# Cross-attention loop: queries and probabilities turned by VectorE blocks and DRAM in place of TensorE

**Trace summary.** The page is one execution under the profiler, slowest core; times in us unless marked ns, Lnnn a source line. Parts: engine busy times, 40 slices in busy tenths (PEclk is TensorE's granted clock), DMA queues, the critical chain, the costliest instruction groups (busy, mean ns, idle before and its releaser), DMA issues. The chain is left out here.

```text
span 817.7 us, 12326 instructions
## 1 busy us (share of the span) xinstructions
PE 778.1 (95%) x4006; PEld 656.2 (80%) x4006; DVE 497.2 (61%) x1078; ACT 409.5 (50%) x1563; POOL 367.5 (45%) x331
## 2 busy tenths in 40 slices
PE   6999999999999999999999999999999789499997
PEld 5788787888888888888888888888887668378885
DVE  6675431555656556565565666565567659994636
ACT  4465234565565656656565565656555533122221
POOL 5443425353644544635635536446234569900101
PEclk9999999999999999999999999999999989799999
DMA  9532001100100101001001011010010312200101
GB/s 304 178 128 78 14 14 52 40 26 27 53 27 26 50 4 53 26 27 51 27 26 53 13 41 53 1 52 27 1 52 1 117 52 87 80 1 1 52 0 52
DMA packets 23455, 40.19 MB, mean 49 GB/s; under 512 B 3040, under 2 KB 5216, under 8 KB 23392
## 3 DMA queue, kind: packets, MB, share of 16 engines
q1 hardware_dynamic: 23392, 39.41, 15.0%
HBM read 37.30 MB, written 2.10 MB: 48 GB/s over the span
## 5 line engine op out<-in xcount | busy, mean ns | idle before, releaser
L729 ACT ACTIVATE sx<-sx,neg_max 128x128 f32<-128x128 f32 x256 | 99.7, 390 | 164.2 <-DVE neg_max L970 164.2
L461 POOL TENSOR_TENSOR q_rstd<-q_ms,neghalf 128x4 f32<-128x4 f32 x64 | 64.6, 1009 | 229.0 <-DVE q_ms L956 228.9
L974 DVE RECIPROCAL rsum<-esum 128x4 f32<-128x4 f32 x64 | 11.4, 178 | 107.7 <-ACT sx L729 107.7
L986 DVE TENSOR_TENSOR x<-x,bank 128x512 f32<-128x512 f32 x64 | 44.0, 687 | 50.5 <-PE bank L1342 50.5
L1310 PEld LDWEIGHTS bank<-k_t,q_t 128*128 128x128 f32 x512 | 67.8, 193 | 7.2 <-ACT q_t L613 2.2
L1291 PE MATMUL bank<-wq_hi_a,x_hi 128*128 128x512 f32 x176 | 72.4, 412 | 0.0
L1340 PE MATMUL bank<-wo_hi_a,at_hi 128*128 128x512 f32 x176 | 72.4, 412 | 0.0
L965 DVE SCALAR_TENSOR_TENSOR sx<-bank,q_rstd,mask_sb 128x128 f32<-128x128 f32 x256 | 71.5, 342 | 0.0
L461 POOL TENSOR_TENSOR rstd<-ve,neghalf 128x1 f32<-128x1 f32 (+1 forms) x18 | 11.8, 654 | 132.5 <-DVE ve L925 126.8
L1310 PE MATMUL bank<-k_t,q_t 128*128 128x128 f32 x512 | 68.6, 278 | 1.9 <-ACT q_t L613 1.9
L1293 PE MATMUL bank<-wq_hi_a,x_lo 128*128 128x512 f32 x176 | 69.3, 394 | 0.0
(11 more groups left out here) (182 smaller groups left out, 2166.4 us busy)
## 6 DMA issues: line engine op xcount, KB each, us to landing
raw<-wq_t SPq DMA_DIRECT2D x32, 256.0 KB, 2.9
raw<-wo_t SPq DMA_DIRECT2D x32, 256.0 KB, 2.8
raw<-w SPq DMA_DIRECT2D x24, 256.0 KB, 2.7
cols<-x_cols SPq DMA_DIRECT2D x8, 256.0 KB, 3.0
ctx_raw<-ctx_t SPq DMA_DIRECT2D x8, 256.0 KB, 4.4
wk_raw<-wkv_t SPq DMA_DIRECT2D x8, 256.0 KB, 5.3
rows<-x_rows SPq DMA_DIRECT2D x8, 256.0 KB, 2.8
x<-x_nat SPq DMA_DIRECT2D x2, 1024.0 KB, 9.0
```

Of the source, the lines that this page charges most:

```text
L461: return pool.tensor_tensor(dst, src, neghalf[:, 0:n], ALU.pow)
L729: ins = act.activation(sx[:, h, :], sx[:, h, :], ACT.Exp, bias=neg_max[:, h:h + 1], accum_out=esum[:, h:h + 1])
```

**Starting point.**

| what the profile shows | value |
| --- | --- |
| median of three runs | 819.25 us |
| the profiled execution's own time, and its span | 819.46 us, 817.7 us |
| TensorE products busy | 778.1 us (95%) |
| VectorE, ScalarE, GpSimd busy | 497.2 us (61%), 409.5 us (50%), 367.5 us (45%) |
| between 400 and 500 us: TensorE, VectorE, ScalarE busy | 100.00, 59.26, 60.83 us |
| granted TensorE clock in that stretch | 1.00 of full speed |
| one squaring of a 128x128 tile on ScalarE (L717) | 284 ns |
| 128x512 remainder on VectorE (L817), 128x512 scaling of probabilities (L977) | 691 ns, 766 ns |
| issue to landing of a 256 KB transfer: weights `wq_t`, weights `wo_t`, store of the output | 2.9, 2.8, 2.0 us |

**Reference program.**

```python
# x, ctx: (8, 128, 512); 32 query heads, 8 key/value heads, head size 128
q = (x @ q_proj_w.T).reshape(B, 128, 32, 128).transpose(0, 2, 1, 3)
k = ...; v = ...                          # 8 heads each, repeated 4 times
q = rmsnorm(q, q_norm_w); k = rmsnorm(k, k_norm_w)
scores = jnp.einsum('bhqd,bhkd->bhqk', q, k) / np.sqrt(128) + mask
attn = jax.nn.softmax(scores, axis=-1)
out = jnp.einsum('bhqk,bhkd->bhqd', attn, v)
out = out.transpose(0, 2, 1, 3).reshape(B, 128, 32 * 128) @ o_proj_w.T
x = layernorm(x + out)                    # before it: self-attention, after it: experts
```

**Modification.** The products with an identity that turned queries and probabilities are gone. VectorE turns every 32x32 block of the projected queries from PSUM into `q_b`; SyncE writes `q_b` to DRAM with one transfer and reads it back with four, each of 128 pieces of 512 bytes, so that the blocks come to lie as the whole turned tile needs them. The probabilities take the same way through `p_b` and `p_dram` into `pt`. ScalarE now scales the probabilities by the reciprocal of the sum, in place in `sx`, which VectorE did before into a second buffer `pr`. ScalarE's copies of the queries (`q_n`, `q_t`) are gone. The product of the probabilities with the values runs two steps behind the scores in place of one, and the queries are projected three steps ahead in place of two. The columns of the query weights are reordered on the host; in the scores the stationary operand is read with a stride of four elements. The weight loads are spread over the steps on SyncE, and the first loads and units of the experts are interleaved anew with the last steps.

```diff
+            def q_out(t):
+                n = t % 2
+                sp.wait_ge(s.q_blocked, t + 1)
+                after(sp, s.q_in_dma[n], 16 * NB * (t // 2))
+                sp.dma_start(q_dram[n], q_b[:, n, :]).then_inc(s.q_out_dma[n], 16)
+            def q_in(t):
+                n = t % 2
+                sp.wait_ge(s.q_out_dma[n], 16 * (t // 2 + 1))
+                after(sp, s.s_done, t - 1)
+                blocks = q_dram[n].rearrange("(i c) (j f) -> j c i f", i=NB, j=NB)
+                for j in range(NB):
+                    sp.dma_start(q_t[NR * j:NR * j + NR, n].rearrange("p (i r) h -> p i (r h)", i=NB),
+                                 blocks[j]).then_inc(s.q_in_dma[n], 16)
+            def p_out(t):
+                n = t % 2
+                sp.wait_ge(s.p_blocked, t + 1)
+                after(sp, s.p_in_dma[n], 16 * NB * (t // 2))
+                sp.dma_start(p_dram[n], p_b[:]).then_inc(s.p_out_dma[n], 16)
+            def p_in(t):
+                n = t % 2
+                sp.wait_ge(s.p_out_dma[n], 16 * (t // 2 + 1))
+                after(sp, s.p_lo_done, t - 1)
...
+            for i in range(NT):                      # SyncE
+                if i + 3 < NT:
+                    q_out(i + 3)
+                p_out(i)
+                p_in(i)
+                if i + 3 < NT:
+                    q_in(i + 3)
+                if j == 0 and g < G - 1:
+                    load_wq(4 * g + 6)
...
             for i in range(NT):                      # ScalarE
                 if i >= 2:
                     save_attention(i - 2)
                 exps(i)
-                if i >= 1:
+                normalise(i)
+                if 1 <= i < LAST:
                     save_p(i - 1)
-                if i + 1 < NT:
-                    save_q(i + 1)
-                if i + 2 < NT:
-                    copy_q(i + 2)
-                    square_q(i + 2)
+                if i + 3 < NT:
+                    square_q(i + 3)
...
+            def block_q(t):                          # VectorE
+                dve.wait_ge(s.q_done, t + 1)
+                after(dve, s.q_out_dma[t % 2], 16 * (t // 2))
+                dve.transpose(out=q_b[:, t % 2, :].rearrange("p (j r h) -> p j h r", j=NB, h=R),
+                              in_=pb[Q_BANKS[t % 2]][:].rearrange("p (j h c) -> p j h c", j=NB, h=R)).then_inc(s.q_blocked, 1)
+            def block_probs(t):
+                dve.wait_ge(s.p_normed, t + 1)
+                after(dve, s.p_out_dma[(t - 1) % 2], 16 * ((t + 1) // 2))
+                dve.transpose(out=p_b[:].rearrange("p (j h r) -> p h j r", j=NB, h=R),
+                              in_=sx[:].rearrange("p h (j c) -> p h j c", j=NB)).then_inc(s.p_blocked, 1)
...
                 if i + 1 < NT:
                     mean_q(i + 1)
+                scores(i)
                 if i >= 2:
                     attention_rest(i - 2)
-                scores(i)
                 if b >= 1:
                     ln_apply(2 + b, b - 1)
-                normalise(i)
-                if i >= 1:
+                row_recip(i)
+                if i + 3 < NT:
+                    block_q(i + 3)
+                block_probs(i)
+                if 1 <= i < LAST:
                     p_rest(i - 1)
...
             for i in range(NT):                      # TensorE
                 scores(i)
-                if i + 2 < NT:
-                    queries(i + 2)
+                if i >= 2:
+                    attend(i - 2)
+                if i + 3 < NT:
+                    queries(i + 3)
                 if i >= NT - 4:
                     turn_x2(i - NT + 4)
-                if i >= 1:
-                    turn_p(i - 1)
-                if i + 1 < NT:
-                    turn_q(i + 1)
                 if i >= 2:
                     project_out(i - 2)
-                if i >= 1:
-                    attend(i - 1)
```

More of the change, by code:

```diff
@@ L42 @@
 RING = 6
+NR = 32
+NB = P // NR
 SELF_SCALE = float(P) ** -0.5
@@ L102, in __init__ @@
         self.q_done = sem("q_done")
-        self.q_copied = sem("q_copied")
+        self.q_blocked = sem("q_blocked")
         self.q_squared = sem("q_squared")
@@ L113, in __init__ @@
         self.s_rsum = sem("s_rsum")
-        self.p_done = sem("p_done")
-        self.p_turned = sem("p_turned")
+        self.p_normed = sem("p_normed")
+        self.p_blocked = sem("p_blocked")
         self.p_hi_done = sem("p_hi_done")
@@ L152, in __init__ @@
         self.x_dma = [sem(f"x_dma{i}") for i in range(2)]
+        self.q_out_dma = [sem(f"q_out_dma{i}") for i in range(2)]
+        self.q_in_dma = [sem(f"q_in_dma{i}") for i in range(2)]
+        self.p_out_dma = [sem(f"p_out_dma{i}") for i in range(2)]
+        self.p_in_dma = [sem(f"p_in_dma{i}") for i in range(2)]
 def after(eng, sem, value):
@@ L255, in build @@
         sx = sb("sx", [P, R, P])
-        pr = sb("pr", [P, R, P])
-        pt_hi = sb("pt_hi", [P, R, P], F32R)
-        pt_lo = sb("pt_lo", [P, R, P], F32R)
+        p_b = sb("p_b", [P, R * P])
+        pt_hi = sb("pt_hi", [P, R * P], F32R)
+        pt_lo = sb("pt_lo", [P, R * P], F32R)
         at_hi = sb("at_hi", [P, R, P], F32R)
         at_lo = sb("at_lo", [P, R, P], F32R)
+        pt = sb("pt", [P, 2, R * P])
         assert cur[0] <= at_k_only
@@ L266, in build @@
         wo_lo_a = sb("wo_lo_a", [P, 4, D], F32R)
-        q_n = sb("q_n", [P, 2, R, P])
-        q_t = sb("q_t", [P, 2, R, P])
+        q_b = sb("q_b", [P, 2, R * P])
+        q_t = sb("q_t", [P, 2, P, R])
         def wq_slot(m):
@@ L304, in build @@
         hid = sb("hid", [P, 2, HALF_T])
-        cur[0] = at["q_n"]
+        cur[0] = at["q_b"]
         gate_b = sb("gate_b", [P, E, D])
@@ L392, in load_wo @@
                 sp.dma_start(raw[:, 2 + m % 2, :], wo_t[m]).then_inc(s.wo_dma[m % 2], 16)
[L394 to L417, removed]
+            def q_out(t):
[20 more added lines that the diff above has]
+                after(sp, s.p_lo_done, t - 1)
+                blocks = p_dram[n].rearrange("(i c) (j f) -> j c i f", i=NB, j=NB)
+                for j in range(NB):
+                    sp.dma_start(pt[NR * j:NR * j + NR, n].rearrange("p (i f) -> p i f", i=NB),
+                                 blocks[j]).then_inc(s.p_in_dma[n], 16)
             def load_ff(first, end):
@@ L423, in load_ff @@
                     sp.dma_start(raw[:, n % 4, :], (w1, w2)[w][e, k * P:(k + 1) * P, :]).then_inc(s.ff_dma[n % 4], 16)
-            load_ff(0, 4)
+            load_wq(0)
+            load_wq(1)
+            load_wo(0)
+            load_wo(1)
+            for m in range(2, 6):
+                load_wq(m)
+            q_out(0)
+            q_in(0)
+            load_wo(2)
+            q_out(1)
+            q_in(1)
+            load_wo(3)
+            q_out(2)
+            q_in(2)
+            for i in range(NT):
+                g, j = i // B, i % B
+                if i + 3 < NT:
[6 more added lines that the diff above has]
+                    load_wq(4 * g + 6)
+                if j == 1 and g < G - 1:
+                    load_wo(4 * g + 4)
+                if j == 2 and g < G - 1:
+                    load_wq(4 * g + 7)
+                if j == 3 and g < G - 1:
+                    load_wo(4 * g + 5)
+                if j == 4 and g < G - 1:
+                    load_wo(4 * g + 6)
+                if j == 5 and g < G - 2:
+                    load_wq(4 * g + 8)
+                if j == 6 and g < G - 2:
+                    load_wq(4 * g + 9)
+                if j == 7 and g < G - 1:
+                    load_wo(4 * g + 7)
+                if i == NT - 6:
+                    sp.wait_ge(s.wq_lo_done, 4 * G)
+                    sp.wait_ge(s.wo_lo_done, 4 * G)
+                    load_ff(0, 4)
+                if i == NT - 2:
+                    load_ff(4, 6)
             sp.wait_ge(s.s_done, NT)
@@ L428, in _ @@
                 sp.dma_start(gate_b[:, e, :], gate_wt[e:e + 1, :].to_broadcast([P, D])).then_inc(s.gate_dma, 16)
[L429 removed]
+            load_ff(6, 24)
             sp.wait_ge(s.at_lo_done, LAST + 1)
@@ L699, in _ @@
                 save_values(j)
[L702 to L705, removed]
             def square_q(t):
-                act.wait_ge(s.q_done, t + 1)
+                act.wait_ge(s.q_blocked, t + 1)
                 after(act, s.q_mean, t - 1)
@@ L713, in square_q @@
                     act.wait_ge(s.k_squared, 2 * B)
-                if t == LAST:
-                    act.wait_ge(s.row_sums, 1)
+                heads = lambda a: a.rearrange("p (j h c) -> p h j c", j=NB, h=R)
                 for h in range(R):
-                    ins = act.activation(junk[:, bass.ts(h, P)], pb[Q_BANKS[t % 2]][:, bass.ts(h, P)], ACT.Square,
+                    ins = act.activation(heads(junk[:])[:, h], heads(pb[Q_BANKS[t % 2]][:])[:, h], ACT.Square,
                                          accum_out=q_ss[:, t % 2, h:h + 1])
                 ins.then_inc(s.q_squared, 1)
[L721 to L724, removed]
             def exps(t):
```

(89 more changed lines are left out.)

20 lines of the change are left out of this document (4 added, 16 removed).

**Predicted.** TensorE, busy throughout the loop, was taken as the bound; with three other loops close, 7.58 us a step saves 0.36 over some 61 steps, 22 us, less about 7 for the DRAM round trip: 804 us, 780 to 842.

**Effect.** Change in run time: +5.0%.

The kernel after takes 860.48 us (median of four runs, 857.22 to 863.86) against 819.41 us before: a ratio of 1.0505, with a 95% interval of 1.046 to 1.0551. The profiled execution has a span of 855.5 us, and TensorE, now with fewer products, is busy for 791.5 us in place of 778.1.

A forecast was written before the change was run, and what follows sets the result against it.

The forecast's parts named there:

- TensorE's floor: TensorE's busy time per step of the 64-step loop: 7.94 us before, forecast to become 7.15 us.
- the two removed groups: TensorE's turns of the probabilities and of the queries in each step, said to hold it for 0.79 us.
- the expected gain of 50 us: What the lower TensorE floor was worth over 64 steps; not all expected, as three other loops come near it.
- SyncE's loop: SyncE's round per step: ten transfers and a weight load, about 5.2 us, plus some 2.3 us waiting for the write: 7.5 us.
- The strongest other side: 512-byte-piece transfers take over 1 us longer, SyncE's loop goes to 8.3 us, kernel near 843 us; chance of slower 0.36.
- the 8.3 that was said: SyncE's loop in us a step if the transfers of 512-byte pieces take over 1 us longer.
- The round trip of the probabilities: Probabilities' path through DRAM, from block turn to split and add: 14.7 us with two steps to run in, 7.35 a step.
- VectorE's round: Loop from masked scores through reciprocal, ScalarE's scalings, block turn, remainder, add and mean, with semaphore hops: about 7.2 us.
- The longer start: DRAM round trip paid once when the pipeline fills and once at the last step: about 7 us lost.

**Why the prediction was wrong.**

The prediction said 804 us, 780 to 842, and the kernel took 860.48 us, 5% more than before.

**The step that failed first: TensorE's floor.** The prediction subtracted the two removed groups, 0.79 us, from the step and let the score products stay as they were. They did not. The change reads the turned queries with a stride of four elements as the stationary operand, and one weight load then takes 329 ns in place of 192; the group of score products takes 1.65 us in place of 0.81. Put into the kernel before, with nothing else of the change, this stride took it from 819 to 870.61 us. So the expected gain of 50 us was given back at once in the same step, which stays at 7.89 us. The stride stood in the diff, and the prediction gave it no term. The subtraction itself was sound: with adjacent elements read in place of every fourth, many steps take 7.03 us, against the floor of 7.15 forecast.

**What made it slower: work of other engines that came too late.** The main cause of the 41 us is not the stride but two orders of work, and putting them right gave back 37 of them. First, the queries are now projected three steps ahead, but GpSimd still splits the last two weight tiles of the next key/value head (into high and low parts) in the sixth of the eight steps of a head, where TensorE already needs them. TensorE waits 17.8 us for weights in the loop, and after some of these waits the granted clock falls to its lower level, 0.50. With the splits one step earlier the kernel took 843.74 us, 16.7 us less. Second, SyncE issues in order and stood waiting for the probabilities' write to land (131.6 us between 200 and 640 us) before it went on to the queries' reads and the weights. With the splits early and that wait filled by other issues the kernel took 823.38 us, another 20.4 us less. The prediction gave the first no term: it did not ask who must deliver a step earlier when the projection moves a step ahead. The parts do not simply add up. With the stride alone taken out of the change the kernel still took 860.07 us, since the late weights and the queue then set the time; with both orders put right the stride was worth 20.6 us, and without it (adjacent elements read, which mixes the heads) the kernel took 802.75 us, close to the 804 forecast.

**SyncE's loop was named, and mis-sized.** The prediction put it at 7.5 us a step: eleven issues, 5.2 us, and 2.3 us of waiting for the probabilities' write. With the stride taken out, so that TensorE no longer hides it, the queue ran without rest at 7.8 to 8.1 us a step. The issues came to 5.1 us, as forecast; the waiting, counted from the end of the write's issue, to 2.8 and 3.0. The 2.3 us were read from transfers of the kernel before; here the queries' write goes out just ahead. With the splits put right as well, but the queue's order left, the kernel still took 844.19 us, and TensorE waited 43.4 us for the probabilities between 200 and 600 us.

**The strongest other side named the wrong transfer.** It said that the transfers of 512-byte pieces would take over 1 us longer and lead to 843 us. The reads of these pieces land 2.0 us after their issue (median), as fast as the stores of the output did before. Nor does SyncE wait for them in its round: it does so only before it writes the same buffer again, two steps later. It was the wait for the write that came out longer than assumed, by 0.5 to 0.7 us a step. An addition of over 1 us to 7.5 would also give over 8.5 and not the 8.3 that was said.

**The round trip of the probabilities was not the limit.** It was put at 7.35 us a step. With the splits early, SyncE's order changed and the stationary operand read from adjacent elements (of mixed heads, so the scores are not the reference's), the kernel took 802.75 us, at 7.4 us a step on average and 7.03 in the shortest. So the round trip, on average, takes no more than 7.4 us; whether it is 7.35 was not tested. VectorE's round was put at 7.2; in the kernel after it is 7.88, of which it waits 0.83 for the score products, so 7.05 of its own by this estimate. Neither is what set the time of this change.

**The longer start was about right.** Some 7 us were forecast for the round trip paid when the pipeline fills and at the last step. The fourth step starts 5.9 us later than before (164.66 in place of 158.75), and the time from the sixtieth step to the end is 1.1 us longer.

**What to carry to other kernels.**

When a turn is moved off TensorE, look at how the turned operand lies in memory for the engine that reads it next: here a stationary operand read four float32 elements apart cost as much as the turns that were saved, one read two apart cost nothing to speak of. When work is moved a step ahead, move everything that feeds it, and on a queue that issues in order put what can go at once into the wait for what cannot. With all three put right, by a layout with a stride of two, early splits and the reads of the probabilities first, the way through DRAM took 789.17 us, 3.5% less than the kernel before.

**What the runs showed of the hardware.**

- A float32 weight load of 128 columns took 188, 197, 262 and 329 ns with strides of 1, 2, 3 and 4 elements.
- The stride of four slows other engines too: ScalarE's 128x512 copy took 1069 ns writing with it and 1110 ns reading with it, against 579 ns without; VectorE's block turn of a 128x512 tile took 1090 ns writing with it, 703 ns with a stride of two.
- Four issues of SyncE took 1.85 us for 256 KB each in the kernel before and in most steps 1.74 to 1.81 us for 64 KB each in 512-byte pieces after: the size made little difference in these rows, and eleven issues a step are 5 us of one queue. Single groups took longer, up to 2.83 us in the kernel after.
- The same write of the probabilities, 256 KB to DRAM, landed after 3.2 us (median) in the kernel after, and after 2.0 us with the queue's order changed, where it went out about 1 us behind the queries' write and not straight behind it. In the kernel after itself, the reads that wait for this write followed 2.0 us after one issued 1.06 us behind the queries' write, and 3.3 us after one issued 0.52 us behind. That the queries' write is the cause is argued from these rows, not tried.
